# Cold chunks of the first tile turned by VectorE, one-hots by ScalarE, zeros on TensorE, other layer passes beside the last tile

### What does this kernel compute?

```python
vi = embeddings[:, I, :]                      # (2048, 780, 32)
vj = embeddings[:, J, :]
z = einsum('bke,kef,bkf->bk', vi, W, vj)      # (2048, 780)
h = concatenate([z, dense_ctx], axis=1)       # (2048, 796)
h = maximum(h @ W_top1 + b_top1, 0)           # 512
h = maximum(h @ W_top2 + b_top2, 0)           # 256
y = h @ W_top3                                # 1
```

### What was edited?

Every tile's cold chunks are now gathered from the one joined table and turned by VectorE; `turn` and its evictions are gone, as are the separate tables and the identity matrix. VectorE adds the rows' offsets for the first tile ahead of its first comparison, in seven small instructions, and GpSimd waits for each. The first chunk is turned behind the third group, no longer ahead of the second. Three one-hots of the first tile's look-ups are made by ScalarE. TensorE multiplies zeros 16 times ahead of its first look-up and 6 times between the first chunk and the second. The look-ups of the second tile begin one group earlier. Beside the last tile, passes are laid out anew: two in one place only within one sum; halves in the last tile's own first layer; the last quarter of that layer is summed wholly in one bank beside the groups and evicted by ScalarE. Behind the groups the second layer begins with that quarter. What is left out below are declarations, loads and waits renumbered to match.

```diff
+ZEROS_FIRST, ZEROS_BETWEEN = 16, 6
...
-    plan.append(("hid1", TILES - 1, 0, (Z_BLOCKS - 1, None)))
+    plan.append(("hid1", TILES - 1, LAST_QUARTER, (Z_BLOCKS - 1, None)))
...
-LOOK_UPS = {(1, 0): (1, (3, 3, 2)), (1, 1): (4, (3, 3, 2)), (1, 2): (8, (3, 3, 2, 2)),
+LOOK_UPS = {(1, 0): (0, (3, 3, 2)), (1, 1): (4, (3, 3, 2)), (1, 2): (8, (3, 3, 2, 2)),
             (2, 0): (13, (2, 2, 1, 1, 1, 1)), (2, 1): (20, (2, 2, 1, 1, 1, 1)), (2, 2): (27, (2, 2, 2, 2, 1, 1)),
             (3, 0): (34, (2, 2, 1, 1, 1, 1)), (3, 1): (41, (2, 2, 1, 1, 1, 1)),
             (3, 2): (47, (2, 2, 2, 2, 1, 1))}
-FIRST_TURN_AT = {0: (0, 3), 7: (0, 4), 12: (0, 5), 19: (0, 6), 26: (0, 7), 33: (0, 8), 40: (0, 9)}
+FIRST_TURN_AT = {2: (0, 3), 6: (0, 4), 12: (0, 5), 19: (0, 6), 26: (0, 7), 33: (0, 8), 40: (0, 9),
+                 52: (1, 3), 56: (1, 4)}
...
-FIRST_BLOCK_TURN_AT = {52: (1, 3), 56: (1, 4)}
...
+EARLY_ON_ACT = [((0, 5),), ((1, 4),), ((2, 5),)]
+
+
 def on_act(n, c, k):
 
+    if n == 0:
+        return any((c, k) in some for some in EARLY_ON_ACT)
...
 PART = 4
-
-LAST_BESIDE = {40: [("hid1", TILES - 1, 0, (PART, None))],
-               42: [("hid1", TILES - 1, 0, (PART + 1, 0))], 43: [("hid1", TILES - 1, 0, (PART + 1, 1))]}
+LAST_QUARTER = HID1 // P - 1
+
+TWO_IN_FIVE = 2
 
 
 def passes():
@@ -198,41 +204,57 @@
                 for t in range(sums):
                     yield kind, n, m, t, 0 < t < sums - 1
         yield "out", n, 0, 0, False
-    for m in range(HID1 // P):
+    for m in range(LAST_QUARTER):
         for t in range(PART):
             yield "part", TILES - 1, m, t, False
-
-
-def spread_passes(left, split):
-
-    whole = 0
-    for kind, n, m, t, can_split in left:
-        if kind == "out":
-            yield [(kind, n, m, (x, None)) for x in range(HID2 // P)]
-        elif split and whole >= WHOLE_PASSES and can_split:
-            yield [(kind, n, m, (t, 0))]
-            yield [(kind, n, m, (t, 1))]
-            whole = 0
-        else:
-            yield [(kind, n, m, (t, None))]
-            whole += 1
+    for t in range(Z_BLOCKS - 1):
+        yield "hid1", TILES - 1, LAST_QUARTER, t, t > 0
+
+
+def whole_pass(kind, n, m, t):
+    return [(kind, n, m, (x, None)) for x in range(HID2 // P)] if kind == "out" else [(kind, n, m, (t, None))]
+
+
+def spread_passes():
+
+
+    left = list(passes())
+    since_halves = since_two = 0
+    for n in range(1, TILES):
+        behind = []
+        for _ in later_tile(n):
+            if behind:
+                yield behind.pop()
+                continue
+            if not left:
+                yield []
+                continue
+            kind, tile, m, t, can_split = left.pop(0)
+            halves = can_split and (tile == TILES - 1 if n == TILES - 1 else since_halves >= WHOLE_PASSES)
+            if halves:
+                behind = [[(kind, tile, m, (t, 1))]]
+                since_halves = 0
+                yield [(kind, tile, m, (t, 0))]
+                continue
+            since_halves += 1
+            here = whole_pass(kind, tile, m, t)
+            if n == TILES - 1:
+                since_two += TWO_IN_FIVE
+                if since_two >= 5 and left[0][:3] == (kind, tile, m) and (tile < TILES - 1 or kind == "part"):
+                    here += whole_pass(*left.pop(0)[:4])
+                    since_two -= 5
+            yield here
 
 
 def beside_later_tiles():
 
-    left = passes()
-    spread, together = spread_passes(left, True), spread_passes(left, False)
+    layers = spread_passes()
     for n in range(1, TILES):
         turns = {k: (n, c) for c, k in TURN_AT[n].items()}
         if n + 1 < TILES:
             turns |= {k: (n + 1, c) for c, k in NEXT_TURN_AT[n].items()}
         for k, _ in enumerate(later_tile(n)):
-            if n < TILES - 1:
-                layers = next(spread)
-            else:
-                layers = next(spread, []) if k == 0 else sum((next(together, []) for _ in range(1 + (k % 3 == 0))), [])
-                layers = layers + LAST_BESIDE.get(k, [])
-            yield layers + ([("block", *turns[k], 0)] if k in turns else [])
+            yield next(layers) + ([("block", *turns[k], 0)] if k in turns else [])
...
-    cold_ids = ids[:, list(FIELD[HOT * PER:])].reshape(TILES, BLOCKS, DIM, COLD, PER)[1:].transpose(4, 2, 3, 0, 1)
-    out["cold_ids"] = np.ascontiguousarray(cold_ids).reshape(P, COLD, -1)
+    cold_ids = ids[:, list(FIELD[HOT * PER:])].reshape(TILES, BLOCKS, DIM, COLD, PER).transpose(4, 2, 0, 3, 1)
+    out["cold_ids"] = np.ascontiguousarray(cold_ids).reshape(P, TILES, COLD, BLOCKS)
...
+        zeros = prod[:, 0, 0, :].bitcast(BF16)[:, 0:TB]
...
-            if n > 0 and c >= HOT:
+            if c >= HOT:
                 engine.wait_ge(turned, BLOCK_TURN[n, c] + 1)
             else:
-                engine.wait_ge(aux_taken, made_by(n, c))
-
-        def made_by(n, c):
-            return JOB["hot" if c < HOT else "turn", n, c] + 1
+                engine.wait_ge(aux_taken, JOB["hot", n, c] + 1)
...
                 if q >= ROW_SLOTS:
-                    n, c = (q - ROW_SLOTS) // COLD, HOT + (q - ROW_SLOTS) % COLD
-                    if n == 0:
-                        pool.wait_ge(aux_filled, FILLS["turn", n, c])
-                    else:
-                        pool.wait_ge(turned, BLOCK_TURN[n, c] + 1)
-
-            pool.wait_ge(ids_loaded, 16)
-            for c in range(HOT, CHUNKS):
-                q = turns_to(0, c) - 1
-                await_slot(q)
-                for s in range(PER):
-                    field = FIELD[PER * c + s]
-                    for b in range(BT):
-                        nc.gpsimd.indirect_dma_start(
-                            rows[:, q % ROW_SLOTS, b, s * DIM:(s + 1) * DIM], None, x[f"tbl_{field}"],
-                            bass.IndirectOffsetOnAxis(ap=ids_all[:, b, field:field + 1], axis=0),
-                        ).then_inc(gathered[q % ROW_SLOTS], 16)
-
-            pool.wait_ge(rows_known, COLD)
-            for n in range(1, TILES):
+                    pool.wait_ge(turned, q - ROW_SLOTS + 1)
+
+
+            for n in range(TILES):
                 for c in range(HOT, CHUNKS):
+                    pool.wait_ge(rows_known, c - HOT + 1 if n == 0 else 2 * COLD)
                     q = turns_to(n, c) - 1
                     await_slot(q)
                     for j in range(BLOCKS):
-                        at = (n - 1) * BLOCKS + j
                         b, first = j // PER, j % PER * DIM
                         nc.gpsimd.indirect_dma_start(
                             rows[:, q % ROW_SLOTS, b, first:first + DIM], None, x["tables"],
-                            bass.IndirectOffsetOnAxis(ap=row_of[:, c - HOT, at:at + 1], axis=0),
+                            bass.IndirectOffsetOnAxis(ap=row_of[:, n, c - HOT, j:j + 1], axis=0),
...
+            act.dma_start(cold_ids[:, 0], x["cold_ids"][:, 0]).then_inc(first_cold_ids_loaded, 16)
+            act.dma_start(base[:, :], x["base"]).then_inc(first_cold_ids_loaded, 16)
...
+            def early_matrices(part):
+                for c, k in EARLY_ON_ACT[part]:
+                    for half in range(2):
+                        compare(HOT_STEP[0, c, k], half)
...
+            act.wait_ge(first_loaded[0], 16)
+            early_matrices(0)
...
+                        if j - half < len(HOT_STEPS) and ON_ACT[j - half] and HOT_STEPS[j - half][0] > 0:
...
-                elif kind == "turn":
-                    act.wait_ge(aux_filled, FILLS[kind, n, c])
-                    nc.scalar.activation(et(n, c), aux_ps[:, :], ACT.Copy).then_inc(aux_taken, 1)
+                    if n == 0 and c + 1 < len(EARLY_ON_ACT):
+                        early_matrices(c + 1)
...
+            def find_first_rows(c):
+                if c == 0:
+                    dve.wait_ge(first_cold_ids_loaded, 32)
+                nc.vector.tensor_scalar(row_of[:, 0, c, :], cold_ids[:, 0, c, :], base[:, c:c + 1], None,
+                                        ALU.add).then_inc(rows_known, 1)
...
+            nc.vector.memset(zeros, 0.0).then_inc(zeros_made, 1)
             split(FIRST[0], 0, first_loaded[0])
+            for c in range(COLD):
+                find_first_rows(c)
...
-            for m in range(HID1 // P):
-                dve.wait_ge(aux_filled, len(FILLS) + m)
+            for m in range(LAST_QUARTER):
+                dve.wait_ge(aux_filled, len(FILLS) + m + 1)
                 if m == 0:
-                    dve.wait_ge(aux_taken, TAKEN_BY_ACT)
-                second = aux_ps[:, :] if m == 0 else last_bank(m)
-                nc.vector.tensor_tensor(h1[:, m, :], second, h1[:, m, :], ALU.add).then_inc(h1_summed, 1)
...
+            def multiply_zeros(many):
+                for _ in range(many):
+                    nc.tensor.matmul(t_ps[T_SLOTS - 1][:, 1, :], zeros[:, 0:P], zeros, start=True, stop=True)
+
             def look_up(n, c, k):
                 j = HOT_STEP[n, c, k]
```

(72 more changed lines are left out.)

15 lines of the change are left out of this document (6 added, 9 removed).

### What does the profiler show before the change?

One profiled execution on the slowest core, in us unless ns is written; L12 is line 12 of the kernel. 1 busy time (PEld: TensorE's weight loads), 2 busy tenths in 40 slices (PEclk: granted clock), 3 DMA queues, 4 the chain that ended last, 5 costly groups with the idle time before them and its releaser, 6 DMA issues.

```text
span 641.3 us, 16960 instructions
## 1 busy us (share of the span) xinstructions
PE 619.7 (97%) x7702; PEld 165.5 (26%) x7702; DVE 535.1 (83%) x526; ACT 140.1 (22%) x164; POOL 432.5 (67%) x452
## 2 busy tenths in 40 slices
PE   4799999999999999999999999999999999999998
PEld 2333323323232222222222222222222222211223
DVE  6998999999999888988888888888887777776862
ACT  1066787477730000000100000000000001001001
POOL 4777777777777777777777777777777777770000
PEclk9899999999999999999999999999999999999999
DMA  7931222000014000010000010000110000010000
GB/s 238 317 81 50 46 50 47 14 14 15 15 16 161 15 15 16 14 15 14 15 14 16 15 16 15 14 15 14 16 15 14 15 14 14 17 14 2 2 1 0
DMA packets 24217, 22.70 MB, mean 35 GB/s; under 512 B 8321, under 2 KB 22545, under 8 KB 24017
## 3 DMA queue, kind: packets, MB, share of 16 engines
q0 software_dynamic: 14336, 7.37, 7.8%
q1 hardware_dynamic: 9392, 13.76, 6.9%
q10 hardware_dynamic: 416, 0.49, 0.3%
HBM read 21.58 MB, written 0.01 MB: 34 GB/s over the span
## 4 chain that ended last, share of the span: by engine, by line
PE 93%; ACT 3%; DVE 3%; DMA 1%; issue 1%; ACTq 0%
PE z_ps L773 30%; PE t_ps L752 27%; PE aux_ps L799 14%; PE aux_ps L726 9%; PE t_ps L757 6%; PE aux_ps L808 3%; DVE onehot L648 2%; PE t_ps L813 1%; PE t_ps L817 1%; DMA ids<-in_hot_ids 1%; ACT onehot L570 1%; PE aux_ps L786 1%; ACT onehot L573 1%; DVE rest L636 0%; ACT h L604 0%
## 5 line engine op out<-in xcount | busy, mean ns | idle before, releaser
L549 POOL DMA_INDIRECT rows<-in_tables,row_of x336 | 318.8, 949 | 102.4 <-issue 102.4
L662 DVE TENSOR_TENSOR prod<-t_ps,et_odd 128x1024 f32<-128x1024 f32 x180 | 208.2, 1201 | 51.5 <-PE t_ps L752 43.4
L662 DVE TENSOR_TENSOR prod<-t_ps,et_even 128x1024 f32<-128x1024 f32 x180 | 208.1, 1200 | 27.2 <-PE t_ps L752 23.1
L773 PE MATMUL z_ps<-prod,pick_sb 128*32 128x512 f32 x1560 | 212.7, 604 | 0.0
L536 POOL DMA_INDIRECT rows<-in_tbl,ids_all x112 | 113.4, 1013 | 41.1 <-issue 33.8
L752 PE MATMUL t_ps<-et_hot,w 32*64 32x512 f32 x1408 | 100.0, 613 | 0.7 <-ACT et_even L600 0.7
L773 PEld LDWEIGHTS z_ps<-prod,pick_sb 128*32 128x32 f32 x1560 | 31.5, 108 | 163.2 <-DVE prod L662 100.5
L726 PE MATMUL aux_ps<-onehot,numbers_raw 128*32 128x512 bf16 x392 | 45.4, 395 | 12.7 <-DVE onehot L648 12.7
L799 PE MATMUL aux_ps<-z_even,w 128*32 128x512 f32 (+1 forms) x440 | 55.4, 538 | 0.7 <-ACT z_even L577 0.7
L648 DVE TENSOR_SCALAR onehot<-ids,numbers_raw 128x2048 bf16<-128x2048 int16 (+1 forms) x82 | 55.2, 717 | 0.9 <-DMA ids<-in_hot_ids 0.9
L570 ACT ACTIVATE onehot<-ids,numbers_raw 128x1024 bf16<-128x1024 int16 x44 | 50.1, 1139 | 20.0 <-PE aux_ps L726 18.6
(11 more groups left out here) (46 smaller groups left out, 293.9 us busy)
## 6 DMA issues: line engine op xcount, KB each, us to landing
ids<-in_hot_ids SPq DMA_DIRECT2D x12, 512.0 KB, 6.9
rows<-in_tables,row_of POOLq DMA_INDIRECT x336
rows<-in_tbl,ids_all POOLq DMA_INDIRECT x112
w<-in_w SPq DMA_DIRECT2D x1, 1792.0 KB
w<-in_pairs SPq DMA_DIRECT2D x2, 576.0 KB, 10.7
w<-in_pairs SPq DMA_DIRECT2D x2, 448.0 KB, 9.4
numbers_raw<-in_hot SPq DMA_DIRECT2D x1, 640.0 KB, 9.2
w<-in_pairs SPq DMA_DIRECT2D x2, 320.0 KB, 8.9
```

Of the source, the lines that this page charges most:

```text
L549: nc.gpsimd.indirect_dma_start(rows[:, q % ROW_SLOTS, b, first:first + DIM], None, x["tables"], bass.IndirectOffsetOnAxis(ap=row_of[:, c - ...
L662: nc.vector.tensor_tensor(prod[:, g % PROD_SLOTS, 2 * half:2 * half + size, :], ps[:, 0:size, :], et(n, right).unsqueeze(1).to_broadcast([ ...
L773: last = nc.tensor.matmul(z_ps[col * DIM:(col + 1) * DIM, :], pick[:, slot, :], prod[:, g % PROD_SLOTS, u, :], start=(g == column[0]), sto ...
```

### What were the times without the change?

| | before |
|---|---|
| median of 3 runs | 642.83 us (642.36 to 643.36) |
| the profiled execution, its own time | 643.11 us |
| its span in the profile | 641.3 us |
| TensorE busy | 619.7 us (97%) |
| VectorE busy | 535.1 us (83%) |
| ScalarE busy | 140.1 us (22%) |
| GpSimd busy | 432.5 us (67%) |
| granted TensorE clock, mean | 0.997 |

### What happened to the run time?

The kernel needs nearly the same time, 0.40% more.

| | before | after |
|---|---|---|
| median of 13 runs each | 643.25 us (642.36 to 643.53) | 646.37 us (643.16 to 648.06) |
| ratio after to before | | 1.0040, 95% interval 1.0027 to 1.0053 |
| profiled execution, its own time | 643.11 us | 645.31 us |
| span | 641.3 us | 643.5 us |

The change made the kernel 0.4% slower, about 2.6 us.

What follows compares the result with a forecast made beforehand. Behind the first 30 us TensorE was taken to set the pace, while VectorE can follow. First tile 4.5, start 2 and last tile 2 sum to 8.5 us saved, about 634.5 us, 631 to 638.5 in 8 of 10 cases.

Steps and rivals of the forecast that it cites:

- The step that failed: First tile: gathers, 1.3 us apart, should still land ahead of each turn; no size of its own.
- The way to the other side: First tile: VectorE waits for gathers or is full, seven turns each stop both engines 1.3 us more; 645 us; slower 0.06.
- The start: Kernel start: three one-hots to ScalarE, zeros raise the clock, against up to 1.5 us of row additions; net 2 us.
- The first tile: 28 transposes leave TensorE, 5.7 us with idle time; 1.2 us given back for VectorE's block transposes; net 4.5 us.
- The last tile: Layer passes paired only inside one sum spare about 2 us of TensorE's waits for evictions of h and y.
- The end: Behind the last group: same matmuls, back to back in both kernels, so no change.

### Why was the prediction wrong?

The forecast was 634.5 us, 8.5 us faster than before; the kernel became 2.6 us slower by the ratio.

**The step that failed** is the one that said of the gathers, 1.3 us apart, that they should still land ahead of each turn. It looked at their spacing, and not at how long before each turn the last one was issued. (Tiles are counted from 1 here, chunks from 0.) In the kernel before, the turn of tile 3, chunk 4, began 3.5 us after its last gather, and rows take 2.4 us to land: there was 1.1 us of room. In tile 4 there was less: two turns began 2.6 and 3.0 us after their last gather, the second after a wait of 0.2 us. So even with gathers that are not late about 1.1 us at most of what the start and the first tile were to gain could pass that turn where it stands. (With five turns placed one to three groups later the changed kernel took 644.26 us: the two waits went, and part of what they had cost came back at later turns.)

The change also made the gathers late. GpSimd waited for a row addition on VectorE, which waited for offsets that were loaded third on ScalarE's queue and landed at 9.6 us. The first gather was issued at 10.15 us in place of 7.68 and took 2.7 us in place of 1.2, and by tile 3 the stream was 5.6 us late. That lateness is the main cause of the loss: VectorE waited 2.1 us at tile 2, chunk 7, and 3.4 us at tile 3, chunk 4, where before it waited 0.1 us, and TensorE's granted clock fell to half for 3.4 us behind the second wait, at a price of about 1.5 us. With that one load of 3.5 KB moved to the head of SyncE's queue, and all else of the change kept, the gathers were 5.5 us earlier and the kernel took 638.47 us, 0.9928 of before, where the changed kernel takes 1.0040 of it. The turn of tile 3, chunk 4, began 5.3 us earlier, and the 1.5 us of half clock were spared: together the 6.8 us by which the profiled span is shorter. That run also lets VectorE's and TensorE's work start 3 us earlier, but that alone doesn't reach the end. With the loads of ScalarE's queue put in another order, VectorE and TensorE were 4.7 us later through the first tile and the gathers 0.5 us earlier by tile 3, and the span was 0.6 us shorter. In the kernel before, gathers held back by 7.2 us at their start, with nothing else altered, cost 5.4 us, there at TensorE's first transposes.

Even with the load moved 4 us are missing to the forecast. The start and the first tile had brought 3.5 us by the 57th group; 2.3 of them were lost at tile 3, chunk 4, where VectorE waited 2.8 us for rows whose last gather was issued within 0.2 us of its time before. What was left at the end, 4.6 us in the profile, is about what the new layout of the last tile's passes brings alone (4.0 us in the profile).

**The way to the other side** named in the forecast, VectorE held by its own order in front of missing rows, was what happened, with 645 us said and 646.4 measured. That the number is so near is luck. Seven times 1.3 us on top of what the turns save would by the forecast's own terms give about 648 us (643 less 4 for the start and the last tile, plus 9.1), and it was taken for a matter of the seven turns in the first tile; there the turns began at least 3.4 us after their last gather and none waited. It was two turns of later tiles, which the change doesn't touch: 5.5 us of waits, and a half clock worth about 1.5 us.

**The start**, forecast at 2 us gained with at most 1.5 us of row additions against it: the additions took 1.1 us, but the wait for their data 4.1 us, which the forecast left out though the offsets' load stood in the diff. The first comparison came 3.5 us later and the first group 0.7 us later. The zeros ended at 6.4 us, TensorE idled to 11.6 us, and the first look-ups ran at half rate as before. With the load moved, the first look-up started at 8.6 us at full rate, and the first group was 2.0 us earlier than before, the forecast's number. So this step had the mechanism right and left out a wait.

**The first tile**, forecast at 4.5 us: from the first group to the 57th, which has the same work but for the turns, it took 172.5 us before and 171.0 us after, so 1.5 us were gained. The windows 60:200 of before and then of the kernel with the load moved (length, busy us of TensorE, its weight loads, VectorE, ScalarE and GpSimd, granted clock) show where the work went:

```profile
60.00:200.00 140.00, 138.21 (x1900) 42.60 (x1896) 128.02 (x138) 88.30 (x93) 107.09 (x109) 1.00 0.15 26
```

```profile
60.00:200.00 140.00, 139.98 (x1904) 41.35 (x1896) 133.83 (x146) 84.59 (x87) 107.08 (x109) 1.00 0.17 34
```

VectorE was busy for 128.0 of 140 us before and for 133.8 with its turns. TensorE's 5.7 us were freed, but 4.2 of them did not shorten the stretch, where the forecast gave 1.2 back. From the first group to the 57th TensorE's weight loads waited 4.7 us for ScalarE's evictions before, and not at all with the load moved; in place of that they waited 2.8 us for chunks that VectorE turned, and 2.8 us more than before for its products and one-hots. That VectorE's share of the work is the reason is read from these traces; no run isolated it.

**The last tile**, forecast at 2 us of spared waits: right in its mechanism and too small. The new layout alone made the kernel before 4.3 us faster (639.44 us, ratio 0.9937). All of the 3.6 us of waits for evictions of h and y went (one wait of 0.7 us for an eviction of z came), where the forecast counted about 2: at each of the four places where two passes met across the end of a sum TensorE had waited 0.8 us, and such a group took 4.8 us, one with two passes of one sum 3.8 us. Halves of passes beside groups that had none cost only 0.2 us each (2.5 against 2.3 us for such a group), since VectorE sets the pace there.

**The end** behind the last group was forecast unchanged. From the end of the 199th group's first product to the end of the span it took 23.5 us in both kernels.

The Trainium skill, page "DMA: Bandwidth & Descriptors", section "Issuing engines are not separate DMA queues", says that DMAs started by different engines run on the same 16 DMA engines and interleave, and that spreading them over engines saves only the time to start them. This case's trace agrees in part: the same 3.5 KB landed 7.9 us after issue as third load of ScalarE's queue, 2.2 us after it as the first there, and 2.5 us after it as the first of SyncE's. What counted was the place in the order of issue, and moving it was worth 7 us, where to start the load took 0.45 us.

### What carries over to other kernels?

A stream that never waits (here 448 gathers, 1.25 us apart) has no idle time in which to show how near it is to setting the pace. Measure for each consumer how long after the last issue it starts, less the landing time: that is its room, for a later stream and for an earlier consumer alike. Here it was 1.1 us at tile 3, chunk 4, and at most 0.2 us at two turns of tile 4, so neither could a gain ahead of them come through whole, nor a delay of the stream be hidden. When a change puts a small input in front of such a stream, load that input first and on a queue where nothing stands ahead of it. And where work is moved from one engine to another that is 92% busy, don't count what the first is spared: here 5.7 us off TensorE shortened the first tile by 1.5 us, though VectorE still had 7 of 171 us idle.

### What did the runs show of the hardware?

A short wait of TensorE cost more than itself. Behind 2.0 us of idle time at 343 us the granted clock was 0.5 for 3.4 us, and in the kernel before with late gathers, behind 2.7 us, for 6.8 us. The first cost about 1.5 us: two kernels with it took 300.1 us from the turn in front of it to the end, two without it 298.7 and 298.6. In the second the loss of 2.7 us grew by about 2.4. In the kernel with the load moved a wait of VectorE's of 2.8 us, in which TensorE stood for 1.3 us, had no such stretch behind it. Over its 13 runs the changed kernel's mean clock lay between 0.991 and 0.995, against 0.997 in the profile of before, and its times spread over 4.9 us, against 1.2 us before.

The first gather of a kernel took 1.2 to 1.5 us where it was issued at 7.1 to 7.7 or 13.7 to 14.9 us, and 2.6 to 2.7 us where it was issued at 10.1 to 11.6 us. The DMA engines were busy for 94% or more of 10:13 us, but for 97% or more of 7:9 too, where the gathers are short, so their load alone doesn't explain it; the cause is open. The changed kernel's stream, held back by 3.6 us at first, was only 0.7 us late after 256 gathers; 1.5 us of the 2.9 made up are this one instruction.
